# A fused cross-attention block: first loads in another order and packing, and the late key copies moved behind later masks

## The chip, the cores and the metric

The kernel runs on one core of a Trainium2 chip. The metric is device microseconds of one execution. The kernel before takes 201.45 us (median of three runs, 200.75 to 201.92).

## The reference

There are 16 batches of 256 query rows and 64 context rows, 128 channels, 16 heads of 8 channels. Cut to what matters:

```python
xq  = layer_norm(x, qn_w, qn_b)              # x: 16 x 256 x 128
ctx = layer_norm(context, cn_w, cn_b)        # context: 16 x 64 x 128
q = (xq @ q_w).reshape(B, N, H, D)
k, v = split((ctx @ kv_w).reshape(B, M, 2, H, D))
attn = where(mask, -max, einsum(q, k) * D ** -0.5)
out = einsum(softmax(attn), v).reshape(B, N, C) @ proj_w + proj_b
x = x + out
h = layer_norm(x, n2_w, n2_b)
return x + gelu(h @ fc1_w + fc1_b) @ fc2_w + fc2_b
```

## The kernel before, in words

**Tiles.** The 4096 rows of `x` are 32 tiles of 128 rows, two for a batch, and all lie in `xs`. The context is 8 tiles in `cs`. `w` holds all weights: the four projections in the columns below `W1`, the two layers of the feed-forward part behind.

**Order.** Every engine has a program written out by hand, and semaphores tie them together. There are three phases: a start (loads, statistics, all keys and values, queries of batches 0 to 2), the attention steps 0 to 15, and the feed-forward chunks. SP issues nearly all DMAs, in program order, and a wait in SP's program holds everything behind it.

**The start on VectorE.** It zeroes parts of `km` and `rsel` (L689, L692) and of `mc` (L695), waits for the context (`ld_c`), takes its statistics (L698) and its variance (L651 to L657). Then it waits for `ld_v`, which counts `vec` and `ident`, and goes on with `fcol`, `fold`, `inverse_std(0)`, the normalised context (L711), `wk`, the statistics of the first 8 tiles of `x`, `wq`, and so on without a pause. `inverse_std` needs seeds that ScalarE makes from the variance (L472, L474).

**The start on the others.** ScalarE spreads a 64 x 64 identity over rows of both `km` and of `rsel` (L466, three instructions) before anything else. GpSimd issues four small loads (`row`, `hsel`, `vsel`, `rsel`), then clears rows of the four `qm` with memsets (L350), and later scales `w1` (L356).

**One step i** on TensorE: the first two masked score groups of batch i; the transpose of the maxima of batch i+1; `scores_for_max(i+2)`, four groups, between which stand the other score groups of batch i and the query projection of batch i+3; then numerator and denominator of batch i-1 and the output projection of batch i-2. `scores_for_max(b)` waits for `km_done` (GpSimd has laid out the keys, L368) and for `qm_loaded`: a mask copy (L207) and a copy of the high query half (L281) by DMA. The lower and higher query halves go to `qs` by four more DMAs (L284). SP sends these as `slots(b)`, five DMAs, in step b-3. The mask of batch b goes by `next_mask(b)`, which waits until all scores of batch b-4 are made.

**Keys in quarters.** `khl` holds the keys of all batches as a high and a low part. `key_slots(n)` copies quarter n (batches 4n to 4n+3) to `ks` with four DMAs, two of each part (L272), and these raise `ks_loaded[n]` to 64. SP's order before is: quarter 0; slots 0 and 1; masks 2 and 3; slots 2; quarter 1; slots 3; mask 4; slots 4; quarter 2; mask 5; slots 5; quarter 3; mask 6; then slots and the next mask by turns.

**GpSimd in the steps.** `prepare(b)` waits until all scores of batch b-2 are made and then makes `km` for batch b+1 (L368) and `kbd` for batch b (L376); `prepare_v` and `project_bias` follow (L392, L362). `two(first)` does `prepare(first+1)` and `prepare(first+2)` with what belongs to them. Around its loop stands, in both kernels:

```python
two(2)
two(4)
pool.wait_ge(ks_loaded[2], 64)
pool.wait_ge(ks_loaded[3], 64)
with pool.Fori(0, (B - 8) // 2) as t:
    two(2 * t + 6)
```

Of the kernel before, what the change touches and what calls it, by code (L numbers as in the profile page):

```python
# [28 lines left out]
F32 = mybir.dt.float32  # L29
# [5 lines left out]
P = 128  # L35
# [20 lines left out]
NA = NT - 2 * CH  # L56

WQ, WK, WV, WP, W1, W2 = 0, C, 2 * C, 3 * C, 4 * C, 4 * C + HID
WCOLS = W2 + HID
# [5 lines left out]

def xattn_block(nc, x, ctx_in, mask, mask_t, weights, vecs, rows, ident_in, hsel_in, vsel_in,
                rsel_in, ident_m_in, out):
    stack = ExitStack()
    with stack:
# [3 lines left out]
        def sem(name):  # L73
# [5 lines left out]
        w = sb("w", [P, WCOLS], F32)  # L79
        vec = sb("vec", [P, 6 + KH], F32)  # L80
        row = sb("row", [P, 2, C], F32)
        ident = sb("ident", [P, P], F32)
        hsel = sb("hsel", [P, HG], F32)
        vsel = sb("vsel", [P, 2, R], F32)
        ident_m = sb("ident_m", [P, M], F32)
        rsel = sb("rsel", [P, NPAIR, P], F32R)
# [67 lines left out]

        ld_w, ld_f, ld_v, ld_c, ld_k, ld_t, ld_m = (
            sem("ld_w"), sem("ld_f"), sem("ld_v"), sem("ld_c"), sem("ld_k"), sem("ld_t"), sem("ld_m"))
        ld_x = [sem(f"ld_x{n}") for n in range(3)]
# [14 lines left out]
        qm_loaded = [sem(f"qm_loaded{p}") for p in range(4)]  # L172
        ld_i, ident_spread = sem("ld_i"), sem("ident_spread")
        zero_rsel, zero_km, zero_qm, ones_set = sem("zero_rsel"), sem("zero_km"), sem("zero_qm"), sem("ones_set")
# [69 lines left out]
        @block.sync  # L244
        def _(sp):

            for par in range(2):
                sp.sem_inc(yo_free[par], 16)
            sp.dma_start(ident_m[RM:P, :], ident_m_in).then_inc(ld_i, 16)
            sp.dma_start(cs[:, :, :], ctx_in).then_inc(ld_c, 16)  # L250
            sp.dma_start(xs[:, 0:XC[1], :], x[:, 0:XC[1], :]).then_inc(ld_x[0], 16)
            sp.dma_start(vec[:, :], vecs).then_inc(ld_v, 16)
            sp.dma_start(ident[:, :], ident_in).then_inc(ld_v, 16)
            sp.dma_start(mkw[:, :, :], mask).then_inc(ld_k, 16)
            sp.dma_start(mktw[:, :], mask_t).then_inc(ld_t, 16)
            sp.dma_start(w[:, 0:W1], weights[:, 0:W1]).then_inc(ld_w, 16)
            sp.dma_start(xs[:, XC[1]:XC[2], :], x[:, XC[1]:XC[2], :]).then_inc(ld_x[1], 16)
            sp.dma_start(w[:, W1:WCOLS], weights[:, W1:WCOLS]).then_inc(ld_f, 16)
            sp.dma_start(xs[:, XC[2]:XC[3], :], x[:, XC[2]:XC[3], :]).then_inc(ld_x[2], 16)

            def slot_rows(s):

                return slice(0, R) if s == 0 else slice(R + s - 1, P, G - 1)

            def key_slots(n):


                cols = slice(256 * n, 256 * n + 256)
                for part, done in enumerate((k_hi, k_split)):
                    sp.wait_ge(done, n // 2 + 1)  # L270
                    for s in (part, part + 2):
                        sp.dma_start(ks[slot_rows(s), :, cols].bitcast(F32), khl[:, part, cols].bitcast(F32))\  # L272
                          .then_inc(ks_loaded[n], 16)

            def slots(b, turn):


                for part, done in enumerate((qhi_done, qlo_done)):
                    sp.wait_ge(done, b + 1)
# [12 lines left out]
            for b in range(2):
                slots(b, b)
            for b in range(2, 4):
                copy_mask(sp, b, b)
            slots(2, 2)
            key_slots(1)
            slots(3, 3)

            def next_mask(b, turn):  # L300

                sp.wait_ge(t_mm, value(sp, 4 * b - 12))
                copy_mask(sp, b, turn)

            next_mask(4, 0)
            slots(4, 0)
            key_slots(2)
            next_mask(5, 1)
            slots(5, 1)
            key_slots(3)  # L310
            next_mask(6, 2)
            with sp.Fori(0, B // 4 - 2) as t:
                for e in range(6, 10):
                    slots(4 * t + e, e % 4)
                    next_mask(4 * t + e + 1, (e + 1) % 4)
            slots(B - 2, 2)
            next_mask(B - 1, 3)
            slots(B - 1, 3)

            ov = out.rearrange("b (t p) c -> p (b t) c", p=P)  # L320

            def store(j, par):
                first, ready = value(sp, CH * j), value(sp, j + 1)
                sp.wait_ge(y_done, ready)
                sp.dma_start(ov[:, ds(first, CH), :], yo[par][:, :, :]).then_inc(yo_free[par], 16)

            with sp.Fori(0, NCH // 2 - 1) as t:
                store(2 * t, 0)
                store(2 * t + 1, 1)
            store(NCH - 2, 0)  # L330

            for half in range(2):
                sp.wait_ge(y_done, NCH + half)
                t = CH // 2 * half
                sp.dma_start(ov[:, NT - CH + t:NT - CH + t + CH // 2, :], yo[1][:, t:t + CH // 2, :])\
                  .then_inc(yo_free[1], 16)

            sp.wait_ge(yo_free[0], 16 * (NCH // 2) + 16)
            sp.wait_ge(yo_free[1], 16 * (NCH // 2) + 32)
# [3 lines left out]
        def _(pool):  # L343
            pool.dma_start(row[:, :, :], rows.partition_broadcast(P)).then_inc(ld_m, 16)
            pool.dma_start(hsel[:, :], hsel_in).then_inc(ld_m, 16)
            pool.dma_start(vsel[:, :, :], vsel_in).then_inc(ld_m, 16)
            pool.dma_start(rsel[RX:RM, :, :], rsel_in.bitcast(F32R)).then_inc(ld_m, 16)

            for turn in range(4):
                nc.gpsimd.memset(qm[turn][RX:RM, :, :].rearrange("p g n -> p (g n)").bitcast(F32), 0.0)\  # L350
                    .then_inc(zero_qm, 1)

            pool.wait_ge(zero_qm, 4)
            pool.wait_ge(ld_f, 16)
            pool.wait_ge(ld_v, 32)
            nc.gpsimd.tensor_tensor(w1[:, :], w[:, W1:W1 + HID], vec[:, 4:5].to_broadcast([P, HID]), ALU.mult)\  # L356
                .then_inc(w1_done, 1)
            pool.wait_ge(ld_m, 64)

# [80 lines left out]
            def residual(j, par):  # L440
# [16 lines left out]
        def _(act):  # L457
# [3 lines left out]

            act.wait_ge(ld_i, 16)
            for every in (km[0][RM:P, :, :, :].rearrange("p g h m -> p (g h) m"),
                          km[1][RM:P, :, :, :].rearrange("p g h m -> p (g h) m"),
                          rsel[RM:P, :, :].rearrange("p j (e m) -> p (j e) m", m=M)):
                last = nc.scalar.activation(every, ident_m[RM:P, :].unsqueeze(1).to_broadcast([M, H, M]), ACT.Copy)  # L466
            last.then_inc(ident_spread, 1)
# [171 lines left out]
        def _(v):  # L639
# [57 lines left out]
            for u in range(NC):  # L697
# [3 lines left out]

            v.wait_ge(ld_v, 32)
            link(nc.vector.tensor_tensor(fcol[:, 0:1], vec[:, 1:2], vec[:, 0:1], ALU.subtract))
            nc.vector.tensor_scalar(fold[:, 0, :], ones[:, :], fcol[:, 0:1], 1.0 / C, ALU.mult, ALU.mult)\
                .then_inc(wfold_in, 1)
            inverse_std(0, 0, NC)

# [9 lines left out]
            nc.vector.tensor_scalar(wk[:, :], w[:, WK:WK + C], vec[:, 2:3], None, ALU.mult).then_inc(wready, 1)  # L717
            v.wait_ge(ld_x[0], 16)
            link(x_stats(0, XC[1]))

# [70 lines left out]
            for k in range(4):  # L791
                maxima(0, k, 0)
            v.wait_ge(ld_m, 64)
            v.wait_ge(pb_mm, 1)
# [106 lines left out]
        def _(pe):  # L901
            def mm(o, lhsT, rhs, start, stop, **kw):
                return nc.tensor.matmul(o, lhsT, rhs, start=start, stop=stop, **kw)  # L903

            pe.wait_ge(ld_v, 32)
            pe.wait_ge(ld_w, 16)
# [278 lines left out]
def constants():  # L1185
# [15 lines left out]

    return ident, hsel, vsel, rsel, np.eye(M, dtype=np.float32)

# [40 lines left out]
```

## Time and profile before

| | |
|---|---|
| median of three runs | 201.45 us |
| the profiled execution | 201.99 us |
| its span in the trace | 200.2 us |
| granted TensorE clock, mean | 0.982 of 2.4 GHz |
| TensorE matmul busy | 173.1 us |
| VectorE, ScalarE, GpSimd busy | 127.1, 120.7, 101.6 us |

The span is cut into 40 equal slices of 5 us on the page of the profile, with the busy share of each engine in tenths. The steps of the attention can be told apart by TensorE's first score matmul of each.

### The profile page before, as it was taken

To read this page: it belongs to the slowest core of one execution; us is meant where nothing else is said; L and a number is where in the kernel's file an instruction comes from. 1 tells how busy PE (TensorE), PEld (TensorE's weight loads), DVE (VectorE), ACT (ScalarE), POOL (GpSimd) and SP (SyncE) were. 2 spreads that over 40 slices of the span, in tenths; PEclk is the share of its full clock that TensorE was granted. 3 is DMA by queue.
4 is the path that set the end of the run, shared out by engine and by line. 5 is a ranking of instruction groups with operands and counts; after the bars stand their busy time and mean duration, and the time that the engine had idled before them with its cause. 6 is when DMAs were issued, how large, how long until landed. Compare 5 with 4: busy or idle time off the path is not lost.

```text
span 200.2 us, 4514 instructions
## 1 busy us (share of the span) xinstructions
PE 173.1 (86%) x1500; PEld 143.1 (72%) x1500; DVE 127.1 (64%) x350; ACT 120.7 (60%) x245; POOL 101.6 (51%) x86
## 2 busy tenths in 40 slices
PE   0045698979869999999999999889899999999984
PEld 0042478867667788777887778656788998999874
DVE  5589999946535796778867788658497434141111
ACT  6235668767717787777877766734888256336500
POOL 7502299588908777987779777320052022202200
PEclk9999799999969999999999999999999999999999
DMA  4997457565485546444536443000001011001112
GB/s 122 229 412 208 156 182 207 165 183 163 126 237 160 137 132 174 142 134 131 157 133 181 129 137 109 0 0 5 0 0 54 2 52 52 27 25 56 52 44 61
DMA packets 24112, 23.40 MB, mean 117 GB/s; under 512 B 2384, under 2 KB 22992, under 8 KB 23968
## 3 DMA queue, kind: packets, MB, share of 16 engines
q1 hardware_dynamic: 23936, 22.90, 38.5%
q0 software_dynamic: 160, 0.30, 0.9%
q8 instruction: 9, 0.15, 0.3%
q14 instruction: 7, 0.06, 0.1%
HBM read 4.32 MB, written 2.10 MB: 32 GB/s over the span
## 4 chain that ended last, share of the span: by engine, by line
PE 66%; DVE 16%; DMA 6%; SPq 5%; ACT 4%; issue 2%; DVEq 0%; ACTq 0%
PE bank L903 62%; DMA ident<-in_ident 4%; DVE stats L681 3%; DVE mc L751 2%; SPq L272 2%; DMA qm<-qhl 2%; PE bank L1106 2%; PE bank L936 1%; ACT pt L569 1%; SPq L284 1%; DVE allm L668 1%; PE bank L962 1%; DVE cn L711 1%; DVE mean L654 1%; DVE khl L737 1%
## 5 line engine op out<-in xcount | busy, mean ns | idle before, releaser
L751 DVE TENSOR_REDUCE mc<-bank 128x8 f32<-128x512 f32 x64 | 40.8, 680 | 5.2 <-PE bank L903 5.2
L368 POOL TENSOR_TENSOR km<-ks,hsel 32x1024 fp32r<-32x1024 f32 x16 | 30.1, 1883 | 27.5 <-PE bank L903 19.9
L569 ACT ACTIVATE pt<-bank 128x512 f32<-128x512 f32 x64 | 36.6, 598 | 5.5 <-PE bank L903 5.1
L903 PE MATMUL bank<-qs,kbd 128*128 128x256 f32 x128 | 34.7, 299 | 1.8 <-ACT vraw L549 0.6
L625 ACT ACTIVATE pt<-bank,b 128x512 f32<-128x512 f32 x32 | 21.7, 689 | 19.3 <-PE bank L903 19.2
L445 POOL TENSOR_TENSOR cs<-x,row 128x512 f32<-128x512 f32 x8 | 10.3, 1290 | 45.1 <-DVE cn L854 31.7
L903 PE MATMUL bank<-qm,rsel 128*128 128x256 f32 x128 | 32.5, 282 | 0.0
L903 PE MATMUL bank<-km,qm 128*128 128x256 f32 x128 | 28.0, 327 | 3.8 <-DMA qm<-qhl 2.6
L903 PEld LDWEIGHTS bank<-w,pt 128*128 128x128 f32 x256 | 29.7, 192 | 1.6 <-issue 1.0
L376 POOL TENSOR_TENSOR kbd<-ks,hsel 128x1024 fp32r<-128x1024 f32 x16 | 30.1, 1884 | 1.2 <-PE bank L903 1.2
L903 PE MATMUL bank<-w,pt 128*128 128x128 f32 x256 | 29.9, 275 | 0.9 <-DVE cn L854 0.9
L903 PEld LDWEIGHTS bank<-qs,kbd 128*128 128x128 f32 x128 | 24.5, 192 | 3.5 <-ACT pt L569 1.5
L903 PE MATMUL bank<-qs,w1hl 128*128 128x512 f32 x96 | 26.3, 409 | 0.8 <-DVE qs L846 0.8
L903 PEld LDWEIGHTS bank<-qm,rsel 128*128 128x128 f32 x128 | 24.6, 192 | 0.0
L903 PEld LDWEIGHTS bank<-km,qm 128*128 128x128 f32 x128 | 19.6, 196 | 6.2 <-issue 4.9
L903 PEld LDWEIGHTS bank<-qs,w1hl 128*128 128x128 f32 x96 | 16.8, 189 | 4.3 <-DVE qs L846 1.0
L759 DVE TENSOR_TENSOR x<-x,bank 128x256 f32 (+1 forms) x16 | 6.7, 420 | 18.0 <-PE bank L903 18.0
L854 DVE TENSOR_TENSOR cn<-bank,cs 128x512 f32<-128x512 f32 x7 | 4.8, 691 | 20.5 <-PE bank L903 20.5
L903 PE MATMUL bank<-pt,vbd 128*32 128x256 f32 x256 | 17.1, 385 | 0.4 <-DVE on L770 0.4
L903 PE MATMUL bank<-pt,vsel 128*32 128x256 f32 x256 | 16.8, 379 | 0.0
L515 ACT ACTIVATE lnd<-bank 128x256 f32<-128x256 f32 x16 | 6.1, 383 | 16.5 <-PE bank L903 14.5
L491 ACT ACTIVATE xn<-xs,shift,rstd 128x128 f32<-128x128 f32 (+1 forms) x32 | 14.1, 494 | 0.8 <-issue 0.5
(93 smaller groups left out, 269.6 us busy)
## 6 DMA issues: line engine op xcount, KB each, us to landing
qs<-qhl SPq DMA_DIRECT2D x64, 128.0 KB, 2.6
qm<-maskt SPq DMA_DIRECT2D x16, 256.0 KB, 3.3
ks<-khl SPq DMA_DIRECT2D x16, 128.0 KB, 2.8
qm<-qhl SPq DMA_DIRECT2D x16, 128.0 KB, 2.8
out<-cn SPq DMA_DIRECT2D x7, 256.0 KB, 2.3
xs<-in_x SPq DMA_DIRECT2D x2, 512.0 KB, 7.2
xs<-in_x SPq DMA_DIRECT2D x1, 1024.0 KB, 10.9
cs<-in_ctx SPq DMA_DIRECT2D x1, 512.0 KB, 3.7
```

Of the source, the lines that this page charges most:

```text
L368: nc.gpsimd.tensor_tensor(km[par][0:R, :, :, :], ks[0:R, :, ds(M * b, M)].bitcast(F32).unsqueeze(2).to_broadcast([R, G, HG, M]), hsel[0:R, ...
L376: nc.gpsimd.tensor_tensor(kbd[par][:, :, :, :], ks[:, :, ds(M * b, M)].bitcast(F32).unsqueeze(2).to_broadcast([P, G, HG, M]), hsel[:, :].u ...
L445: nc.gpsimd.tensor_tensor(x1b[par][:, :, :], x1[:, ds(CH * j, CH), :], row[:, 1:2, :].to_broadcast([P, CH, C]), ALU.add).then_inc(x1b_done, 1)
L491: last = nc.scalar.activation(xn[par][:, t, :], xs[:, ds(TB * b + t, 1), :].squeeze(1), ACT.Identity, bias=shift[:, ds(NC + TB * b + t, 1) ...
L515: nc.scalar.activation(lnd[:, :], nd[:, N:2 * N], ACT.Ln).then_inc(ln_done, 1)
L569: nc.scalar.activation(pt[par][:, 2 * k:2 * k + 2, :], t_bank[k % 2][:, :].rearrange("p (j n) -> p j n", j=2), ACT.Exp, scale=SCALE).then_ ...
L625: nc.scalar.activation(gl[par][:, k, :], s_bank[k][:, :], ACT.Gelu, bias=b1[:, k:k + 1])\
L681: last = nc.vector.bn_stats(stats[:, NC + t, :], xs[:, t, :])
L751: nc.vector.tensor_reduce(mc[par][:, t, RX + 8 * half:RX + 8 * half + 8], s_bank[k][:, :].rearrange("p (h m) -> p h m", m=M), AX.X, ALU.ma ...
L759: nc.vector.tensor_tensor(x1[:, ds(TB * b, TB), :], x1[:, ds(TB * b, TB), :], pj[:, 0:N].rearrange("p (t c) -> p t c", t=TB), ALU.subtract ...
L854: nc.vector.tensor_tensor(yo[par][:, :, :], t_bank[par][:, :].rearrange("p (t c) -> p t c", t=CH), x1b[par][:, :, :], ALU.add).then_inc(y_ ...
L903: return nc.tensor.matmul(o, lhsT, rhs, start=start, stop=stop, **kw)
```

## The change

- **Loads.** The separate small constants `vec`, `ident`, `hsel` and `vsel` become one array `consts` of 206 columns, loaded with one DMA on SP. The 64 x 64 identity is no longer loaded; ScalarE takes it from `ident`, so its spreading waits for `consts`. SP's order is now context, constants, projection weights, first part of `x`, the two masks, second part of `x`, feed-forward weights, last part of `x`, `row`. Each of the three parts of `x` lies contiguously in HBM.
- **GpSimd** begins with the memsets; its only load left, `rsel`, waits for the first part of `x` and gets a semaphore of its own (`ld_s`), on which TensorE waits before `scores_for_max(0)`. `row` is awaited later.
- **Statistics.** The statistics of `x` tiles 0 to 3 move ahead of `inverse_std(0)`; those of tiles 4 to 7 stay behind `wk`.
- **Key copies.** Quarters 2 and 3 are no longer sent after slots 4 and 5. Their high pairs go between mask and slots of batches 6 and 8, their low pairs between mask and slots of batches 7 and 9. SP's loop is written out.

```diff
+            sp.dma_start(consts[:, :], consts_in).then_inc(ld_v, 16)
+            sp.dma_start(w[:, 0:W1], weights[:, 0:W1]).then_inc(ld_w, 16)
+            sp.dma_start(xs[:, 0:XC[1], :], x_group(0)).then_inc(ld_x[0], 16)
             sp.dma_start(mkw[:, :, :], mask).then_inc(ld_k, 16)
             sp.dma_start(mktw[:, :], mask_t).then_inc(ld_t, 16)
-            sp.dma_start(w[:, 0:W1], weights[:, 0:W1]).then_inc(ld_w, 16)
...
+            sp.dma_start(row[:, :, :], rows).then_inc(ld_m, 16)
...
-            next_mask(4, 0)
-            slots(4, 0)
-            key_slots(2)
-            next_mask(5, 1)
-            slots(5, 1)
-            key_slots(3)
-            next_mask(6, 2)
-            with sp.Fori(0, B // 4 - 2) as t:
-                for e in range(6, 10):
-                    slots(4 * t + e, e % 4)
-                    next_mask(4 * t + e + 1, (e + 1) % 4)
-            slots(B - 2, 2)
-            next_mask(B - 1, 3)
-            slots(B - 1, 3)
+            for b in range(4, B):
+                next_mask(b, b % 4)
+                if 6 <= b < 10:
+                    key_slots(2 + (b - 6) // 2, (b % 2,))
+                slots(b, b % 4)
...
-            pool.dma_start(row[:, :, :], rows.partition_broadcast(P)).then_inc(ld_m, 16)
-            pool.dma_start(hsel[:, :], hsel_in).then_inc(ld_m, 16)
-            pool.dma_start(vsel[:, :, :], vsel_in).then_inc(ld_m, 16)
-            pool.dma_start(rsel[RX:RM, :, :], rsel_in.bitcast(F32R)).then_inc(ld_m, 16)
...
             pool.wait_ge(zero_qm, 4)
+            pool.wait_ge(ld_x[0], 16)
+            pool.dma_start(rsel[RX:RM, :, :], rsel_in.bitcast(F32R)).then_inc(ld_s, 16)
...
-            act.wait_ge(ld_i, 16)
+            act.wait_ge(ld_v, 16)
...
                 .then_inc(wfold_in, 1)
+            v.wait_ge(ld_x[0], 16)
+            x_stats(0, XC[1] // 2)
             inverse_std(0, 0, NC)
...
-            v.wait_ge(ld_x[0], 16)
-            link(x_stats(0, XC[1]))
+            link(x_stats(XC[1] // 2, XC[1]))
```

## Rows read from the trace of the kernel before

**Rows 1.** Page, busy tenths of VectorE in 40 slices
```profile
DVE  5589999946535796778867788658497434141111
```

**Rows 2.** Chain that ended last, in order: start us, us, what
```profile
3.12 7.52 DMA ident<-in_ident
...
52.96 3.87 DMA qm<-qhl
```

**Rows 3.** Timeline of the start: start us, us, engine line, work [idle before]
```profile
0.90 0.61 SPq L249 DMA_DIRECT2D ident_m<-in_ident_m  x1
1.06 1.28 DVE L689 TENSOR_SCALAR km<-ones 32x1024 fp32r<-32x1024 f32 x2
...
1.56 0.56 SPq L250 DMA_DIRECT2D cs<-in_ctx  x1
...
3.03 2.00 ACT L466 ACTIVATE km<-ident_m 64x1024 fp32r<-64x1024 f32 x2 [0.98 <-DMA ident_m<-in_ident_m]
...
4.26 3.62 POOL L350 MEMSET qm<- 32x1024 f32 x4
...
4.93 1.04 ACT L466 ACTIVATE rsel<-ident_m 64x1024 fp32r<-64x1024 f32 x1
...
5.32 1.65 DVE L698 BATCH_NORM_STATS2 stats<-cs 128x6 f32<-128x128 f32 x8 [1.71 <-DMA cs<-in_ctx]
...
7.37 0.54 DVE L654 TENSOR_SCALAR mean<-mean 128x8 f32<-128x8 f32 x1
...
10.66 0.16 DVE L703 TENSOR_TENSOR fcol<-vec 128x1 f32<-128x1 f32 x1 [2.53 <-DMA ident<-in_ident]
...
15.13 1.03 POOL L356 TENSOR_TENSOR w<-w,vec 128x512 f32<-128x512 f32 x1 [7.25 <-DMA w<-in_weights]
15.25 0.94 DVE L654 TENSOR_SCALAR mean<-mean 128x8 f32<-128x8 f32 x1
```

**Rows 4.** Timeline around 34 us, VectorE beside GpSimd
```profile
34.39 0.75 POOL L392 TENSOR_TENSOR vbd<-vraw,vsel 128x256 f32<-128x256 f32 x1
...
34.57 0.60 DVE L654 TENSOR_SCALAR mean<-mean 128x24 f32<-128x24 f32 x1
```

**Rows 5.** Windows: busy us of the engines, granted clock, DMA share, GB/s
```profile
5.00:6.00 1.00, 0.00 (x0) 0.00 (x0) 0.68 (x4) 0.97 (x2) 1.00 (x2) 1.00 1.11 176
...
10.00:11.00 1.00, 0.00 (x0) 0.00 (x0) 0.31 (x2) 0.00 (x0) 0.00 (x0) 1.00 1.07 391
```

**Rows 6.** Timeline, steps 2 to 4: key copies and TensorE
```profile
48.09 4.12 SPq L272 DMA_DIRECT2D ks<-khl  x4
...
53.07 0.37 PE L903 MATMUL bank<-qs,kbd 128*128 128x256 f32 x1
...
57.05 1.22 PE L903 MATMUL bank<-km,qm 128*128 128x256 f32 x4 [2.58 <-DMA qm<-qhl]
...
63.43 0.37 PE L903 MATMUL bank<-qs,kbd 128*128 128x256 f32 x1
```

**Rows 7.** Windows, the clock after that wait, columns as above
```profile
59.50:60.00 0.50, 0.50 (x5) 0.50 (x4) 0.00 (x0) 0.42 (x2) 0.00 (x0) 0.52 0.56 197
```

**Rows 8.** Timeline, steps 5 and 6: keys, queries, masks
```profile
69.72 0.37 PE L903 MATMUL bank<-qs,kbd 128*128 128x256 f32 x1
...
73.33 1.88 POOL L368 TENSOR_TENSOR km<-ks,hsel 32x1024 fp32r<-32x1024 f32 x1 [1.38 <-PE bank L903]
...
74.73 2.54 SPq L284 DMA_DIRECT2D qs<-qhl  x4
...
77.45 0.73 PE L903 MATMUL bank<-km,qm 128*128 128x256 f32 x4
77.50 0.66 SPq L207 DMA_DIRECT2D qm<-maskt  x1
```

**Rows 9.** Copies that write ks, 50 to 62 us; page, DMA issues of qm
```profile
DMA to landing us min/median/max: 2.3/2.6/4.0
...
qm<-qhl SPq DMA_DIRECT2D x16, 128.0 KB, 2.8
```

More of the change, by code:

```diff
@@ L56 @@
 NA = NT - 2 * CH
+NVEC = 6 + KH
+NCONST = P + NVEC + HG + 2 * R
 WQ, WK, WV, WP, W1, W2 = 0, C, 2 * C, 3 * C, 4 * C, 4 * C + HID
@@ L63, in ds, with xattn_block @@
     return bass.ds(start, size)
-def xattn_block(nc, x, ctx_in, mask, mask_t, weights, vecs, rows, ident_in, hsel_in, vsel_in,
-                rsel_in, ident_m_in, out):
+def xattn_block(nc, x, ctx_in, mask, mask_t, weights, consts_in, rows, rsel_in, out):
     stack = ExitStack()
@@ L79, in xattn_block @@
         w = sb("w", [P, WCOLS], F32)
-        vec = sb("vec", [P, 6 + KH], F32)
+        consts = sb("consts", [P, NCONST], F32)
+        ident = consts[:, 0:P]
+        vec = consts[:, P:P + NVEC]
+        hsel = consts[:, P + NVEC:P + NVEC + HG]
+        vsel = consts[:, P + NVEC + HG:NCONST].rearrange("p (a r) -> p a r", a=2)
         row = sb("row", [P, 2, C], F32)
[L82 to L85, printed above, removed]
         rsel = sb("rsel", [P, NPAIR, P], F32R)
@@ L152, in xattn_block @@
         misc = bank[7]
-        ld_w, ld_f, ld_v, ld_c, ld_k, ld_t, ld_m = (
-            sem("ld_w"), sem("ld_f"), sem("ld_v"), sem("ld_c"), sem("ld_k"), sem("ld_t"), sem("ld_m"))
+        ld_w, ld_f, ld_v, ld_s, ld_c, ld_k, ld_t, ld_m = (
+            sem("ld_w"), sem("ld_f"), sem("ld_v"), sem("ld_s"), sem("ld_c"), sem("ld_k"), sem("ld_t"), sem("ld_m"))
         ld_x = [sem(f"ld_x{n}") for n in range(3)]
@@ L172, in xattn_block @@
         qm_loaded = [sem(f"qm_loaded{p}") for p in range(4)]
-        ld_i, ident_spread = sem("ld_i"), sem("ident_spread")
+        ident_spread = sem("ident_spread")
         zero_rsel, zero_km, zero_qm, ones_set = sem("zero_rsel"), sem("zero_km"), sem("zero_qm"), sem("ones_set")
@@ L248, in _, with x_group, key_slots @@
                 sp.sem_inc(yo_free[par], 16)
-            sp.dma_start(ident_m[RM:P, :], ident_m_in).then_inc(ld_i, 16)
+            def x_group(n):
+                first, last = (0, *XC[1:])[n], XC[n + 1]
+                return x[first * P * C:last * P * C].rearrange("(p t c) -> p t c", p=P, c=C)
             sp.dma_start(cs[:, :, :], ctx_in).then_inc(ld_c, 16)
-            sp.dma_start(xs[:, 0:XC[1], :], x[:, 0:XC[1], :]).then_inc(ld_x[0], 16)
-            sp.dma_start(vec[:, :], vecs).then_inc(ld_v, 16)
-            sp.dma_start(ident[:, :], ident_in).then_inc(ld_v, 16)
+            sp.dma_start(consts[:, :], consts_in).then_inc(ld_v, 16)
+            sp.dma_start(w[:, 0:W1], weights[:, 0:W1]).then_inc(ld_w, 16)
+            sp.dma_start(xs[:, 0:XC[1], :], x_group(0)).then_inc(ld_x[0], 16)
             sp.dma_start(mkw[:, :, :], mask).then_inc(ld_k, 16)
             sp.dma_start(mktw[:, :], mask_t).then_inc(ld_t, 16)
-            sp.dma_start(w[:, 0:W1], weights[:, 0:W1]).then_inc(ld_w, 16)
-            sp.dma_start(xs[:, XC[1]:XC[2], :], x[:, XC[1]:XC[2], :]).then_inc(ld_x[1], 16)
+            sp.dma_start(xs[:, XC[1]:XC[2], :], x_group(1)).then_inc(ld_x[1], 16)
             sp.dma_start(w[:, W1:WCOLS], weights[:, W1:WCOLS]).then_inc(ld_f, 16)
-            sp.dma_start(xs[:, XC[2]:XC[3], :], x[:, XC[2]:XC[3], :]).then_inc(ld_x[2], 16)
+            sp.dma_start(xs[:, XC[2]:XC[3], :], x_group(2)).then_inc(ld_x[2], 16)
+            sp.dma_start(row[:, :, :], rows).then_inc(ld_m, 16)
             def slot_rows(s):
                 return slice(0, R) if s == 0 else slice(R + s - 1, P, G - 1)
-            def key_slots(n):
+            def key_slots(n, parts=(0, 1)):
                 cols = slice(256 * n, 256 * n + 256)
-                for part, done in enumerate((k_hi, k_split)):
-                    sp.wait_ge(done, n // 2 + 1)
+                for part in parts:
+                    sp.wait_ge((k_hi, k_split)[part], n // 2 + 1)
                     for s in (part, part + 2):
@@ L300, in next_mask @@
             def next_mask(b, turn):
-                sp.wait_ge(t_mm, value(sp, 4 * b - 12))
+                sp.wait_ge(t_mm, 4 * b - 12)
                 copy_mask(sp, b, turn)
-            next_mask(4, 0)
-            slots(4, 0)
-            key_slots(2)
-            next_mask(5, 1)
-            slots(5, 1)
-            key_slots(3)
-            next_mask(6, 2)
-            with sp.Fori(0, B // 4 - 2) as t:
-                for e in range(6, 10):
-                    slots(4 * t + e, e % 4)
-                    next_mask(4 * t + e + 1, (e + 1) % 4)
-            slots(B - 2, 2)
-            next_mask(B - 1, 3)
-            slots(B - 1, 3)
+            for b in range(4, B):
[3 more added lines that the diff above has]
+                slots(b, b % 4)
             ov = out.rearrange("b (t p) c -> p (b t) c", p=P)
@@ L353, in _ @@
             pool.wait_ge(zero_qm, 4)
+            pool.wait_ge(ld_x[0], 16)
+            pool.dma_start(rsel[RX:RM, :, :], rsel_in.bitcast(F32R)).then_inc(ld_s, 16)
             pool.wait_ge(ld_f, 16)
-            pool.wait_ge(ld_v, 32)
+            pool.wait_ge(ld_v, 16)
             nc.gpsimd.tensor_tensor(w1[:, :], w[:, W1:W1 + HID], vec[:, 4:5].to_broadcast([P, HID]), ALU.mult)\
                 .then_inc(w1_done, 1)
-            pool.wait_ge(ld_m, 64)
             def project_bias(b):
@@ L447, in residual @@
                     row[:, 1:2, :].to_broadcast([P, CH, C]), ALU.add).then_inc(x1b_done, 1)
+            pool.wait_ge(ld_m, 16)
             residual(0, 0)
@@ L465, in _ @@
                           rsel[RM:P, :, :].rearrange("p j (e m) -> p (j e) m", m=M)):
-                last = nc.scalar.activation(every, ident_m[RM:P, :].unsqueeze(1).to_broadcast([M, H, M]), ACT.Copy)
+                last = nc.scalar.activation(every, ident[RM:P, RM:P].unsqueeze(1).to_broadcast([M, H, M]), ACT.Copy)
             last.then_inc(ident_spread, 1)
@@ L700, in _ @@
             variance(stats, 0, NC)
-            v.wait_ge(ld_v, 32)
+            v.wait_ge(ld_v, 16)
             link(nc.vector.tensor_tensor(fcol[:, 0:1], vec[:, 1:2], vec[:, 0:1], ALU.subtract))
@@ L792, in _ @@
                 maxima(0, k, 0)
-            v.wait_ge(ld_m, 64)
+            v.wait_ge(ld_m, 16)
             v.wait_ge(pb_mm, 1)
@@ L903, in mm @@
                 return nc.tensor.matmul(o, lhsT, rhs, start=start, stop=stop, **kw)
-            pe.wait_ge(ld_v, 32)
+            pe.wait_ge(ld_v, 16)
             pe.wait_ge(ld_w, 16)
@@ L1038, in _ @@
             pe.wait_ge(zero_rsel, 1)
+            pe.wait_ge(ld_s, 16)
             for k in range(4):
@@ L1177, in _, with by_group @@
             chunk_steps(pe, mlp, 1)
+def by_group(tiles):
+    return np.concatenate([tiles[:, XC[n]:XC[n + 1], :].reshape(-1) for n in range(3)])
 def slot_row(p):
@@ L1200, in constants @@
                 rsel[H * part + 2 * j + e, j, M * e:M * e + M] = 1
-    return ident, hsel, vsel, rsel, np.eye(M, dtype=np.float32)
+    return ident, hsel, vsel, rsel
 def by_partition(rows, tiles):
@@ L1229 @@
                      *a["fc1_b"].reshape(KH, P)], axis=1)
-    rows = np.stack([a["proj_b"], a["fc2_b"]])
-    ident, hsel, vsel, rsel, ident_m = constants()
-    arrays = {"x": by_partition(a["x"], NT), "ctx": by_partition(a["ctx_1024"], NC), "mask": mask, "mask_t": mask_t, "weights": weights, "vecs": vecs, "rows": rows,
-              "ident": ident, "hsel": hsel, "vsel": vsel, "rsel": rsel,
-              "ident_m": ident_m}
+    rows = np.broadcast_to(np.stack([a["proj_b"], a["fc2_b"]]), (P, 2, C))
+    ident, hsel, vsel, rsel = constants()
+    consts = np.concatenate([ident, vecs, hsel, vsel.reshape(P, 2 * R)], axis=1)
+    arrays = {"x": by_group(by_partition(a["x"], NT)), "ctx": by_partition(a["ctx_1024"], NC), "mask": mask, "mask_t": mask_t,
+              "weights": weights, "consts": consts, "rows": rows, "rsel": rsel}
     arrays = {k: np.ascontiguousarray(v) for k, v in arrays.items()}
```

## The prediction

> **What bounds the kernel now.** I read the page's slices first, then the chain that ended last, then the timeline of the start and of steps 2 to 6. The slices show VectorE nearly full from the third slice to the eighth [rows 1]: the start, up to about 36 us, hangs on VectorE's program, which runs without a gap once it has its constants. Before that it idles: the chain holds 7.52 us for `ident`, from its issue to its landing [rows 2], and 2.53 us of that are plain idle time in front of `fcol` [rows 3]. After the start TensorE is the bound. An undisturbed step is 6.29 us long, from the first score matmul of step 4 to that of step 5 [rows 6, 8]. Step 3 is 10.36 us long, from 53.07 to 63.43 [rows 6], because `scores_for_max(5)` waits 2.58 us for the query copy of batch 5. That copy stood on SP behind the four copies of quarter 2, which were issued from 48.09 to 52.21 [rows 6], and then took 3.87 us [rows 2] where the median is 2.8 [rows 9]. The rest of step 3's excess, 4.07 - 2.58 = 1.5 us, is mainly the clock: the granted clock is half in the window before 60 us [rows 7], so 1.2 of 2.4 GHz, after TensorE had idled.
>
> **Start, without side effects.** The context is issued second, at 1.56, and VectorE begins on it at 5.32 [rows 3], 3.76 us later. Now it is first, at about 0.90: 4.66, a gain of 0.66. The constants (105 KB) follow it directly, so the idle 2.53 before `fcol` goes. Together 3.2 us. What is late next? Statistics and variance end 2.8 us after the context is there (5.32 to the end of L657, by the rows of L698 and L654 and the three short ones behind), so at 7.5; `fcol` and `fold` take 0.4, four statistics 0.8 (half of 1.65), which makes 8.7. The seeds need ScalarE, whose three spreads take 3.04 us [rows 3] and now begin with the constants at about 5.1: they end at 8.1, and the seeds are ready at 8.6. That hides. The first part of `x` is needed at 7.9. Behind the context lie 0.89 MB with it; at 391 GB/s it lands at 7.0, at 176 GB/s at 9.7 [rows 5]. The slow window is one in which GpSimd's loads and the tiny constants ran beside it; both are gone, so I take no wait, and keep 1.9 us as the bound. The moved statistics are the same work, and cost nothing as such. `rsel` is issued by GpSimd after 7 us and wanted by TensorE some 15 us later; `row` is wanted later still. The projection weights lie ahead of `x` and cost nothing more. Everything from there to step 2 hangs on the same VectorE program and moves with it, the SP queue too.
>
> **Start, the memsets.** GpSimd's four memsets stood at 4.26 to 7.88, behind four DMA issues. With these gone they begin at about 0.9, beside VectorE's three zeroing instructions (1.28 for two, the third alike) [rows 3]. This is not free. A small TENSOR_SCALAR at 7.37 took 0.54 and ended with the last memset; one at 15.25 took 0.94 and ended with GpSimd's `w1` at 16.16 [rows 3]; one at 34.57 took 0.60 and ended with GpSimd's `vbd` [rows 4]. So such an instruction waits for the running GpSimd instruction to end. If the two engines alternate and GpSimd is first, three memsets of 0.9 and 2.0 us of zeroing come before the 0.55 for `mc`: VectorE is free at about 6.1, 1.5 us after the context. If VectorE is first, two memsets come between: 0.7 late. If VectorE keeps hold from one instruction to the next it is 0, if all four memsets go first 2.4. I take 1.1, the middle of the two alternating orders, since the rows show waits of one whole instruction. The Trainium skill ("SBUF — State Buffer", section "Who interferes with whom") states the rule: a two-port VectorE instruction such as `tensor_scalar` and a GpSimd instruction lock a shared pair of ports for the whole instruction, whichever is first. By it the loss would be at least that of one memset for each time GpSimd gets in, which speaks against the moved memsets; without it the start would gain the full 3.2.
>
> So the start gains 3.2 - 1.1 = 2.1 us, bounds 0.5 and 3.2.
>
> **Step 3.** Quarter 2 no longer stands between slots 4 and mask 5, so slots 5 go out when the queries are ready, at about 51.1 on the old time axis; the copy takes 2.8 [rows 9] and lands at 53.9, just before `scores_for_max(5)` would run (1.2 us into the step). The gain is the whole excess, 4.07 us.
>
> **The pairs behind masks 6, 7 and 8.** Each adds two issues of 0.6 us to SP. With five issues for the slots and one mask the queue then has 5.0 us of work in a step of 6.3, and the slots still wait for their queries, not for SP. But the transfers lie nearer to the query copy. If each of three became as slow as the one of 3.87 instead of 2.8, with some 0.5 us of slack, 1.7 us would be lost. I take 0.3, as one pair and not four copies lies ahead; below zero there is nothing to win, since no copy of these steps is sped up.
>
> **The wait that the change makes.** GpSimd waits for quarter 3 as a whole before its loop, so before `prepare(7)`, which lays out the keys of batch 8. Until now quarter 3 was there long before. `prepare(7)` ran at 73.33, as soon as the scores of batch 5 were made, and `scores_for_max(8)` used its result at 77.45 [rows 8]. Now the low pair of quarter 3 is issued behind slots 8 and mask 9. Slots 8 can't go sooner: their queries are made in step 5. On the old axis slots 8 end at 77.27 and the mask takes 0.66 [rows 8], to 78.0; the second copy of the pair is issued at 78.6 and lands 2.6 us later [rows 9], at 81.2. Then the layout runs 1.88 us, to 83.1. TensorE, in order, stands at `scores_for_max(8)` from 77.45: 5.7 us. Behind it wait all its later work in step 6, and through that ScalarE, VectorE and SP. With landings of 2.3 to 4.0 [rows 9] the wait is 5.4 to 7.1. The clock falls again: plus the 1.5 us of step 3. Cost 7.2, bounds 6.9 and 8.6. It happens once; from then on quarter 3 is there, and GpSimd's next layout has again to wait only for TensorE. Nor does the idle time come back, since the steps behind are TensorE's own 6.3 us.
>
> **Sum.** -2.1 - 4.1 + 0.3 + 7.2 = +1.3 us. The span of 200.2 becomes 201.5, and the profiled time 201.99 becomes 203.3. The median of the runs lies 0.5 below the profiled time, so in the median 201.45 + 1.3, about 202.8 us.
>
> **Rivals.**
> - *The memsets cost nothing* (VectorE is through before they hold it, or they yield). For it: in the old start VectorE's context wait left 1.7 us, which could swallow a short delay. Against it: the three waits above. Start 3.2, so +0.2: 201.6 us, not slower than before. It decides the sign of what can be measured: with a start gain over 2.4 the change is not slower by more than 1.0 us. Chance 0.25.
> - *More than that*: also `w1` no longer falls on the variance (0.94 instead of 0.17), and the pair lands in 2.3 us. Start 4.0, new wait 6.9 with the clock, no loss at the pairs: -1.2, 200.3 us. Chance 0.10.
> - *The key wait doesn't bite*, as the pair would be issued sooner than I read. Then only gains remain: -2.1 - 4.1 + 0.3 = -5.9, 195.5 us. Against it: program order on SP and the untouched wait on GpSimd. Chance 0.02.
> - *The start gives nearly nothing*: the first part of `x` comes at the slow rate or all memsets go first (start 0.5), and copies are slow (1.0 and 8.0): +4.4, 205.9 us. Against it: the slow rate had company that is gone. Chance 0.13.
> - The forecast, start gain 1.5 to 2.7: chance 0.50, own range 202.0 to 203.8 us.
>
> **Chances.** About 0.5%, 1.0 us, is what a measurement of this kernel can tell from no change. Faster by more: 0.12. Within: 0.33, the first rival and the lower edge of the forecast. Slower by more: 0.55. The range of 8 in 10 goes from 200.9 to 204.8 us; it leaves out the fast cases and the worse half of the slow one.
>
> **What would show it.** In the new profile: VectorE starts on the context at 5.3 to 6.2 us rather than 4.7, with its zeroing instructions stretched; `fcol` has no DMA wait; no wait for a query copy in step 3; and one wait of GpSimd for the copy into `ks`, near 70 us, with TensorE idle for 5 to 7 us and the half clock after it. The prediction is wrong if TensorE has no such gap in step 6, or if `cn` is normalised less than 1 us or more than 3 us sooner than now.

## The result, and the profile after

The changed kernel takes 207.63 us (median of four runs, 206.56 to 208.41) against 201.38 us: 1.031 times as long, 95% interval 1.025 to 1.036. It is slower, as forecast, but by 6.2 us and not by 1.3, and outside the range. The profiled execution took 207.28 us, its span is 205.5 us against 200.2, so the two traces hold 5.3 us of the difference. Medians and ranges in this document are of all runs, but the ratios and their 95% intervals only of those within 1.5% of the fastest run of the same kernel (in experiment 1 that is two of four, and its profile is of one left out).

The start of each attention step (TensorE's first score matmul of a batch) shows where it went:

| step | starts before | starts after | length before | length after | change of the length |
|---|---|---|---|---|---|
| 0 | 33.04 | 30.28 | 6.31 | 6.27 | 0.0 |
| 1 | 39.35 | 36.55 | 7.05 | 9.72 | +2.7 |
| 2 | 46.40 | 46.27 | 6.67 | 6.63 | 0.0 |
| 3 | 53.07 | 52.90 | 10.36 | 6.33 | -4.0 |
| 4 | 63.43 | 59.23 | 6.29 | 6.32 | 0.0 |
| 5 | 69.72 | 65.55 | 6.37 | 7.27 | +0.9 |
| 6 | 76.09 | 72.82 | 6.45 | 14.83 | +8.4 |
| 7 | 82.54 | 87.65 | 6.28 | 6.31 | 0.0 |

The start gains 2.8 us, and the lengths add 8.0: 5.2 us of the 5.3.

First the timeline of the start (columns as in [rows 3]):

```profile
0.76 5.25 POOL L341 MEMSET qm<- 32x1024 f32 x4 [0.29 <-POOLq L1237]
...
1.06 2.62 DVE L682 TENSOR_SCALAR km<-ones 32x1024 fp32r<-32x1024 f32 x2
...
3.71 1.41 DVE L685 TENSOR_SCALAR rsel<-ones 32x1024 fp32r<-32x1024 f32 x1
...
5.59 1.57 DVE L691 BATCH_NORM_STATS2 stats<-cs 128x6 f32<-128x128 f32 x8
...
9.76 1.11 DVE L706 TENSOR_SCALAR cn<-cs,mean,rstd 128x128 f32<-128x128 f32 x4
```

The zeroing takes 4.0 us beside the memsets where it took 2.0 [rows 3], the memsets 5.25 us where they took 3.62. The two engines alternate: their instructions end by turns, GpSimd's at 1.70, 3.14 and 4.57 us, VectorE's at 2.25, 3.68 and 5.12. VectorE begins on the context at 5.59, inside the predicted 5.3 to 6.2. The idle time in front of `fcol` is gone, and `cn` is normalised 1.9 us sooner with four statistics more done.

Then step 1, in the timeline of the changed kernel:

```profile
33.10 0.71 PE L897 MATMUL bank<-km,qm 128*128 128x256 f32 x4 [0.53 <-issue]
...
33.68 0.69 DVE L745 TENSOR_REDUCE mc<-bank 128x8 f32<-128x512 f32 x1 [0.46 <-PE bank L897]
...
35.29 1.91 POOL L360 TENSOR_TENSOR km<-ks,consts 32x1024 fp32r<-32x1024 f32 x1 [2.33 <-PE bank L897]
...
35.36 1.94 DVE L669 TENSOR_TENSOR shift<-allm,shift 128x24 f32<-128x24 f32 x1
...
39.57 0.41 PE L956 MATMUL bank<-consts,mc 128*128 128x128 f32 x2 [1.83 <-DVE mc L745]
```

and the same pair of instructions in the kernel before:

```profile
37.74 0.18 DVE L676 TENSOR_TENSOR shift<-allm,shift 128x24 f32<-128x24 f32 x1
...
38.11 1.88 POOL L368 TENSOR_TENSOR km<-ks,hsel 32x1024 fp32r<-32x1024 f32 x1 [2.27 <-PE bank L903]
```

The VectorE instruction makes the last of the scales and shifts with which `x` is normalised. It took 0.18 us and was through 0.2 us before GpSimd began its layout of the keys, `km`. Now it starts 0.07 us behind `km`, takes 1.94 us and ends 0.10 us after it. The maxima behind it are late, TensorE waits 1.83 us for them, and its granted clock is then 0.50 from 40 to 43 us, so 1.2 of 2.4 GHz. In front of it stands a query copy: TensorE stands still for 0.53 us before 33.10. The row names no releaser, but the high query half of batch 2 landed at 33.01, 4.8 us after its issue; before, that copy took 4.2 us and nothing waited for it. VectorE then waits 0.46 us for TensorE. The page and its list of DMA issues show that copies have become slower; these are the lines of the kernel before and of the changed one:

```profile
q1 hardware_dynamic: 23936, 22.90, 38.5%
...
qs<-qhl SPq DMA_DIRECT2D x64, 128.0 KB, 2.6
qm<-maskt SPq DMA_DIRECT2D x16, 256.0 KB, 3.3
```

```profile
q1 hardware_dynamic: 23856, 23.05, 46.0%
...
qs<-qhl SPq DMA_DIRECT2D x64, 128.0 KB, 3.1
qm<-maskt SPq DMA_DIRECT2D x16, 256.0 KB, 3.7
```

The first line of each has packets, MB and the time of the packets as a share of the span of 16 DMA engines; the others end with the median us from issue to landing. The bytes differ by under 1%, but the time of the packets grows from 38.5% of 200.2 us to 46.0% of 205.5 us, so from 77.1 to 94.5 us. I call this product the DMA time below.

Last, steps 5 and 6 of the changed kernel:

```profile
67.72 0.74 PE L897 MATMUL bank<-km,qm 128*128 128x256 f32 x4 [0.76 <-DMA qm<-qhl]
...
72.82 0.36 PE L897 MATMUL bank<-qs,kbd 128*128 128x256 f32 x1
...
74.03 0.64 SPq L208 DMA_DIRECT2D qm<-maskt  x1
...
74.71 1.27 SPq L277 DMA_DIRECT2D ks<-khl  x2
...
78.98 1.90 POOL L360 TENSOR_TENSOR km<-ks,consts 32x1024 fp32r<-32x1024 f32 x1 [11.26 <-DMA ks<-khl]
...
81.12 1.22 PE L897 MATMUL bank<-km,qm 128*128 128x256 f32 x4 [6.89 <-POOL km L360]
```

Here is the predicted wait: mask 9, the low pair of quarter 3, its landing, GpSimd's layout, and TensorE idle for 6.89 us in front of `scores_for_max(8)`. The four matmuls behind it take 1.22 us instead of 0.73 [rows 8]: the granted clock is 0.50 from 78 to 84 us.

### The profile page after: what moved, and what is told of

Same layout as the page of the kernel before. It is cut to its first block, busy times and chain, and to the rows that moved or that the text cites. A ratio compares the mean times of both kernels' runs of the same rounds, so it can differ in the third digit from the quotient of the medians.

```text
span 205.5 us, 4483 instructions
## 1 busy us (share of the span) xinstructions
PE 175.6 (85%) x1500; PEld 144.8 (70%) x1500; DVE 130.5 (64%) x350; ACT 121.0 (59%) x245; POOL 99.9 (49%) x83
## 4 chain that ended last, share of the span: by engine, by line
PE 72%; DVE 14%; ACT 6%; DMA 3%; issue 2%; POOL 1%; SPq 1%; POOLq 0%; ACTq 0%; DVEq 0%
PE bank L897 67%; PE bank L930 2%; DMA qm<-qhl 2%; PE bank L1101 2%; DMA ks<-khl 2%; PE bank L956 1%; DVE km L682 1%; DVE mc L745 1%; ACT pt L562 1%; DVE shift L669 1%; DVE cn L706 1%; POOL km L360 1%; ACT xn L484 1%; DVE stats L674 1%; DVE stats L691 1%
## 5 line engine op out<-in xcount | busy, mean ns | idle before, releaser
L360 POOL TENSOR_TENSOR km<-ks,consts 32x1024 fp32r<-32x1024 f32 x16 | 30.4, 1903 | 36.6 <-DMA ks<-khl 19.0
L897 PE MATMUL bank<-qs,kbd 128*128 128x256 f32 x128 | 35.3, 303 | 1.5 <-ACT vraw L542 0.6
L897 PE MATMUL bank<-km,qm 128*128 128x256 f32 x128 | 28.8, 334 | 8.6 <-POOL km L360 6.9
L897 PE MATMUL bank<-qm,rsel 128*128 128x256 f32 x128 | 33.2, 286 | 0.0
L368 POOL TENSOR_TENSOR kbd<-ks,consts 128x1024 fp32r<-128x1024 f32 x16 | 30.5, 1905 | 1.3 <-PE bank L897 1.3
L897 PEld LDWEIGHTS bank<-km,qm 128*128 128x128 f32 x128 | 20.3, 202 | 10.9 <-issue 9.7
L897 PEld LDWEIGHTS bank<-qs,kbd 128*128 128x128 f32 x128 | 25.2, 197 | 3.1 <-ACT pt L562 1.0
L897 PEld LDWEIGHTS bank<-qm,rsel 128*128 128x128 f32 x128 | 25.1, 196 | 0.0
L897 PE MATMUL bank<-pt,consts 128*32 128x256 f32 x256 | 16.8, 379 | 0.0
```

The lines of the kernel that those rows point to most:

```text
L360: nc.gpsimd.tensor_tensor(km[par][0:R, :, :, :], ks[0:R, :, ds(M * b, M)].bitcast(F32).unsqueeze(2).to_broadcast([R, G, HG, M]), hsel[0:R, ...
L368: nc.gpsimd.tensor_tensor(kbd[par][:, :, :, :], ks[:, :, ds(M * b, M)].bitcast(F32).unsqueeze(2).to_broadcast([P, G, HG, M]), hsel[:, :].u ...
```

## Experiments

My theory after the result has three causes. GpSimd waits for a quarter that it doesn't need yet (step 6). VectorE's last scales meet GpSimd's layout (step 1). And copies got slower, for a reason still to be found. The rival for each: the loss belongs to the new order of the copies, and moves on when one wait is taken away. "Before" was run on the same chip beside each group; ratios are to it.

**1. The wait where it is needed.**

```diff
             pool.wait_ge(ks_loaded[2], 64)
-            pool.wait_ge(ks_loaded[3], 64)
-            with pool.Fori(0, (B - 8) // 2) as t:
+            with pool.Fori(0, 2) as t:
                 two(2 * t + 6)
+            pool.wait_ge(ks_loaded[3], 64)
+            with pool.Fori(0, 2) as t:
+                two(2 * t + 10)
```

> The changed kernel, with GpSimd's wait for quarter 3 moved from the front of its loop to the front of the pass that lays out the first keys of that quarter (batch 12); the loop is cut in two for it. Theory A (step 6 is long, 14.8 us, only because GpSimd waits for a quarter that it doesn't yet need): TensorE's step 6 falls to 6.3 to 6.8 us, the time falls by 8 us to about 199.5 us. Theory B (the copies themselves are in the way, and the wait moves to a query copy or to the layout of batch 12): step 6 stays above 9 us or a later step takes its place, the time falls by under 4 us.

200.42 us (197.58 to 200.64), ratio 0.987 (0.977 to 0.998). Step 6 is 6.39 us long, and no step behind it exceeds 6.4 up to step 13 (step 14 takes 6.7 in every profile). The layout of the keys of batch 8 no longer waits for a copy; the timeline shows it 3.6 us into the step:

```profile
76.60 1.26 SPq L277 DMA_DIRECT2D ks<-khl  x2
...
78.32 1.90 POOL L360 TENSOR_TENSOR km<-ks,consts 32x1024 fp32r<-32x1024 f32 x1 [1.31 <-PE bank L899]
```

Theory A holds: 8.4 us of step 6 hang on the place of one wait. The pair of copies is still there, and holds nobody.

**2. The layout behind the scales.**

```diff
+            pool.wait_ge(scales_ready, 2)
             prepare(2, 0)
```

> The changed kernel, with one wait added on GpSimd: before it lays out the keys of batch 3 it waits until VectorE has made the last scales of x (0.3 us of waiting at most by the trace). Theory A (step 1 is long, 9.7 us, because a VectorE instruction with both inputs in SBUF met GpSimd's layout and stood 1.94 us, and the clock fell behind it): that instruction takes 0.18 us again, step 1 falls to 7.0 us, the time falls by 2.5 us to about 205 us. Theory B (step 1 is held by the slower copies of the queries of batch 3): the instruction gets short, but step 1 stays above 9 us and the time stays at 207.6 us.

208.38 us (206.25 to 209.08), ratio 1.036 (1.031 to 1.041): no gain. The instruction takes 0.18 us again, and step 1 falls only from 9.72 to 8.32 us. TensorE now waits elsewhere in it:

```profile
35.76 0.18 DVE L670 TENSOR_TENSOR shift<-allm,shift 128x24 f32<-128x24 f32 x1
...
36.51 0.56 SPq L286 DMA_DIRECT2D qm<-qhl  x1
...
40.66 0.71 PE L898 MATMUL bank<-km,qm 128*128 128x256 f32 x4 [2.04 <-issue]
```

The query copy of batch 3 is issued at 36.51, takes 4.1 us and lands at 40.57, just before that matmul; in the kernel before, the same copy took 2.8. So neither theory holds as written. The meeting of the two instructions is real, as Theory A has it. But a slow copy stands right behind it and the time stays, as Theory B has it, though step 1 ends under B's 9 us.

**3 and 4. Each half of the change alone.** The edits are the hunks of the change: 3 has the new loads, constants and statistics with SP's old order of the key copies, 4 has the new order of the key copies in the kernel before.

> The changed kernel's loads, statistics and constants, with the key copies in SP's old order. Theory A (the start gains 2.8 us by step 0 and loses nearly all of it in step 1): about 201.3 us, no change against before; step 3 is long as before (10.4 us), step 6 short. Theory B (the loss in step 1 belongs to the key order): step 1 is 7.0 us and the time is about 198.6 us.

> The kernel before, with the key copies of quarters 2 and 3 in the changed order only. Theory A (the parts add up: step 3 gains 4.0, one query copy behind a pair loses 0.9, step 6 loses 8.4): +5.3 us, about 206.7 us. Theory B (part of step 6's loss is the fall of steps that only the new start brings): +3 us or less.

The start alone: 201.11 us, ratio 0.998 (0.994 to 1.002), no difference. Its step 1 is 9.84 us long, so this loss belongs to the new start and not to the keys. Step 3 is 8.29 us, not 10.4: TensorE waits 1.79 us for the query copy, and its granted clock stays at 1.00. The keys alone: 208.49 us, ratio 1.034 (1.030 to 1.039), 6.65 us above the kernel before (201.84 beside it) and not 5.3. Step 3 is 6.30 us, step 5 is 7.31, step 6 is 16.01:

```profile
82.68 1.21 PE L894 MATMUL bank<-km,qm 128*128 128x256 f32 x4 [7.03 <-POOL km L359]
```

Here step 6 costs 9.6 us and not 8.4, since the granted clock stays at 0.50 up to 88 us, over 5 us of TensorE's work instead of 3. The ratios of the two halves add up to that of the whole (-0.2% and +3.4% against +3.1%); the steps don't quite, as each half shortens step 3. The late query copy of step 5 comes with the key pairs, in a kernel whose other copies are as fast as before.

**5 and 6. The place of the tiles.** The new constants are one tile of 824 bytes a partition, 832 with padding to 32; the tiles that it replaces, with their padding, took 1120. All tiles behind lie 288 bytes lower. `qhl`, `qs` and `qm` started at multiples of 256 bytes and start 224 bytes past one now. Experiment 5 puts a gap into the changed kernel, 6 puts one into the kernel before. Both gaps lie in front of `xn`, so they move only the tiles behind it. By the same count `khl`, `ks` and `maskt`, which lie in front of the gaps, start 32 bytes past a multiple in the kernel before and at a multiple in the changed one. So experiment 6 is the cleaner of the two: against the kernel before it moves the tiles behind the gap and nothing else.

```diff
# 5, the changed kernel
+        sb("gap", [P, 8], F32)
         xn = [sb(f"xn{p}", [P, TB, C], F32) for p in range(2)]
# 6, the kernel before
+        sb("gap", [P, 56], F32)
         xn = [sb(f"xn{p}", [P, TB, C], F32) for p in range(2)]
```

> The changed kernel with an unused tile of 32 bytes a partition in front of the working tiles, so that the query tiles (qhl, qs, qm) start again at multiples of 256 bytes, as they did before; in the changed kernel they start 224 bytes past one. Theory A (the new packing of the constants moved these tiles, and copies from SBUF to SBUF got slower by it: 3.1 against 2.6 us, the DMA queue's share 46.0% against 38.5%; the late query copy of batch 2 is what let VectorE's last scales meet GpSimd's layout): the share falls to 38 to 40%, the qs copies to 2.6 us, the instruction of 1.94 us takes 0.18, step 1 falls from 9.7 to 7.1 us, step 5 from 7.3 to 6.6, step 6 from 14.8 to 14.2 us; the time falls by 4 us to about 203.5 us. Theory B (the copies are slower since they meet more traffic, and the tiles' place has no part): share, steps and time stay.

> The kernel before with an unused tile of 224 bytes a partition in front of the working tiles, so that the query tiles start 224 bytes past a multiple of 256; nothing else differs. Theory A: the queue's share rises from 38.5 to about 46%, the qs copies to 3.1 us, step 1 or step 3 grows by 1 us or more, the time rises by 1 to 4 us. Theory B: nothing changes, 201.4 us.

The changed kernel with its query tiles at multiples of 256: 205.54 us, ratio 1.020 (1.013 to 1.027). The lines are from its page and its timeline:

```profile
q1 hardware_dynamic: 23856, 23.05, 37.6%
...
qs<-qhl SPq DMA_DIRECT2D x64, 128.0 KB, 2.7
...
36.24 0.18 DVE L670 TENSOR_TENSOR shift<-allm,shift 128x24 f32<-128x24 f32 x1
```

The DMA time is 76.3 us, near the 77.1 of the kernel before, and step 1 falls from 9.72 to 7.16 us, with no other edit. Step 6 stays at 14.90, against what I expected. The median falls by 2 us and not by 4, and the ratio's interval overlaps that of the changed kernel a little. In this profile step 0 also starts later (31.87 against 30.28), in part because VectorE waited 0.38 us for the first part of `x`; the rest is not explained.

The kernel before with the same tiles moved off: 206.47 us, ratio 1.024 (1.016 to 1.031), for 224 bytes that nobody reads.

```profile
q1 hardware_dynamic: 23936, 22.90, 46.2%
...
39.44 1.88 POOL L369 TENSOR_TENSOR km<-ks,hsel 32x1024 fp32r<-32x1024 f32 x1 [2.15 <-PE bank L904]
39.50 1.93 DVE L677 TENSOR_TENSOR shift<-allm,shift 128x24 f32<-128x24 f32 x1
...
43.70 0.41 PE L963 MATMUL bank<-ident,mc 128*128 128x128 f32 x2 [1.81 <-DVE mc L752]
```

Its DMA time is 94.4 us, and its step 1 is 10.03 us instead of 7.05. The whole pattern of the changed kernel's step 1 (the stretched instruction, TensorE's wait of 1.8 us) has been made in the old kernel by moving tiles alone. The first link shows too: the query copy of batch 2 took 4.2 us before, 4.8 in the changed kernel, 3.9 in experiment 5 and 4.6 in experiment 6. And it is no accident of one profile: without the wait of experiment 2, the instruction takes 1.92 to 1.94 us in all four profiles with these tiles 224 bytes past (the changed kernel, experiments 1, 3 and 6) and 0.18 us in all three with them at multiples (the kernel before, 4 and 5). The cause of Theory A holds in both directions; its price in experiment 5 does not. Why a start off 256 makes the copies slower is not shown.

**7 and 8. The mends together.** 7 is the changed kernel with the edits of 1, 2 and 5. 8 adds:

```diff
+            pool.wait_ge(zero_rsel, 1)
             for turn in range(4):
                 nc.gpsimd.memset(qm[turn][RX:RM, :, :]
```

> The changed kernel with three mends: query tiles at multiples of 256 bytes, GpSimd's wait for quarter 3 in front of the pass that needs it, GpSimd's layout of the keys of batch 3 behind VectorE's last scales. Theory A (the three causes account for the loss): steps 1 to 14 take 6.2 to 7.1 us each, the time is 201.4 - 2.8 - 4.0 + 0.3 = about 195 us. Theory B (something else is late behind them): above 198 us.

> The same with a fourth mend: GpSimd's first memsets wait until VectorE's zeroing instructions are done. Theory A (VectorE's zeroing is stretched by the memsets from 2.0 to 4.0 us and the start loses about 0.9 us by it): VectorE begins on the context at 4.8 instead of 5.6 us, and the time falls by 0.4 to 0.9 us against the kernel with three mends. Theory B (the start hangs on the landing of the first part of x, at 8.4 us): VectorE begins sooner on the context, waits for x, and the time stays within 0.3 us.

Three mends: 195.73 us, ratio 0.972 (0.965 to 0.979). Steps 1 to 14 take 6.0 to 7.1 us. This beats both kernels, and the causes account for the loss. What the wait of experiment 2 is still worth with the tiles at multiples was not measured: in experiment 5 the instruction is short without it. Four mends: 196.38 us, ratio 0.976 (0.968 to 0.984), no better. At the start the engines no longer stretch each other, and `x` is waited for instead:

```profile
1.06 1.28 DVE L687 TENSOR_SCALAR km<-ones 32x1024 fp32r<-32x1024 f32 x2
...
3.12 3.60 POOL L343 MEMSET qm<- 32x1024 f32 x4 [2.65 <-DVE rsel L690]
4.44 1.65 DVE L696 BATCH_NORM_STATS2 stats<-cs 128x6 f32<-128x128 f32 x8 [0.83 <-DMA cs<-in_ctx]
...
7.63 0.87 DVE L679 BATCH_NORM_STATS2 stats<-xs 128x6 f32<-128x128 f32 x4 [0.23 <-DMA xs<-in_x]
```

VectorE is 1.15 us sooner on the context and 0.75 sooner on `cn` (9.01 against 9.76), yet step 0 starts at 30.76, against 30.86 with three mends. Where the 0.75 us goes is open: the wait for `x` is already in the 9.01, and step 0 started anywhere from 29.66 to 31.98 in the profiles of kernels with this start.

**9 to 12. What the key order is worth, and other places of the tiles.** All four are kernel 7: again as it was, with SP's old key order, and with a gap of 64 or 160 bytes instead of 32 (query tiles 32 or 128 bytes past a multiple of 256).

> The kernel with three mends once more, on the chip of the following three, as their base: 195.7 us.

> The kernel with three mends, with the key copies in SP's old order. Theory A (what the new key order is worth, once GpSimd doesn't wait for it, is the long step 3 of the old order): step 3 takes 9 to 10.4 us instead of 6.3, the time is 3 to 4 us above the kernel with three mends. Theory B (the faster start and the aligned copies shorten step 3 anyway): within 1 us of it.

> The kernel with three mends, with the query tiles 32 bytes past a multiple of 256. Theory A (any place off the multiple costs the same, as at 224): the DMA queue's share rises from 40 to 47%, the time rises by 0.5 to 2 us. Theory B (only some places cost): share and time stay.

> The same, with the query tiles 128 bytes past a multiple of 256. Theory A: as at 32 bytes. Theory B: the share stays at 40% and the time at that of the kernel with three mends, so that half of 256 is enough.

| kernel | us | ratio to before | DMA queue's share | DMA time, us | qs copies, us |
|---|---|---|---|---|---|
| 7 again | 195.61 | 0.976 (0.970 to 0.982) | 40.3% | 77.7 | 2.7 |
| old key order | 198.14 | 0.984 (0.976 to 0.993) | 39.2% | 77.5 | 2.7 |
| 32 bytes past | 198.93 | 0.990 (0.985 to 0.994) | 48.0% | 93.7 | 3.2 |
| 128 bytes past | 196.01 | 0.978 (0.971 to 0.985) | 44.2% | 85.6 | 2.9 |

The old key order has its long step 3 again, 10.45 us, with a wait as in [rows 6]:

```profile
54.36 0.74 PE L910 MATMUL bank<-km,qm 128*128 128x256 f32 x4 [2.44 <-DMA qm<-qhl]
```

That is 4.1 us more than the 6.31 of kernel 7 again. Step 5 gives 0.8 back (6.30 against 7.09), and in the medians 2.5 us are left, with intervals that overlap. So the long step 3 is shown, its price of 3 to 4 us is not. Of the places, 32 bytes past a multiple costs nearly as much DMA time as 224 (16 us against 17 or 18), and 128 about half of it (8 us). In time, 32 bytes cost 3.3 us, more than the 2 forecast, though step 1 is short there (7.24 us, with the wait of experiment 2); 1.6 us of it stand in the profile before step 0. The 0.4 us of 128 bytes are inside the scatter. So it is not all or nothing, and neither theory as written holds for 128.

The Trainium skill ("DMA: Bandwidth & Descriptors", section "How a descriptor splits into AXI transactions") says that a descriptor which starts off a 256-byte boundary is fetched from the boundary below, and that the unused bytes before its start still cost transfer beats. By its way of counting, as an estimate, a row of 1 KB then takes five transactions instead of four. That a start off 256 costs agrees with the runs (76.3 against 94.5 us of DMA time). As an estimate from that section, with its beats of 32 bytes, a row of 1 KB takes 32 beats aligned, 33 at 32 past, 36 at 128 and 39 at 224. This doesn't agree with the order measured: 32 bytes past cost nearly as much as 224, and twice as much as 128. Nor did a place 32 bytes past cost anything that shows where `khl`, `ks` and `maskt` had it: the DMA time is 77.1 us in the kernel before and 76.3 in experiment 5. This was not followed up.

## Why the prediction was wrong

- **"Everything from there to step 2 hangs on the same VectorE program and moves with it, the SP queue too": the step that failed.** The start gained 2.8 us by step 0 and had 0.1 left at step 2 (46.27 against 46.40). Step 1 did not move with VectorE's program: it hung on a query copy and on a meeting of VectorE with GpSimd. I costed the joined constants by their load and didn't ask where the tiles behind them come to lie. The copies between tiles became slower, the query copy of batch 2 took 4.8 us instead of 4.2, and an instruction that had started 0.37 us ahead of GpSimd's layout met it and took 1.94 us instead of 0.18. Experiments 5 and 6 show this. Cost: 2.7 us, in no term of the sum and in no rival.
- **The new wait**: the mechanism was right in every link, the size was off, 8.4 against 7.2 us. The clock cost the 1.5 us that I took, but the wait is 6.89 instead of 5.7. From the start of step 6 the second copy was issued at the predicted time, but it landed 3.2 us later and not 2.6. GpSimd then took 0.4 us from the landing to its instruction and TensorE 0.24 us behind it, and I had put both at nothing. The 2.6 was the median of the copies between 50 and 62 us [rows 9]. Slower tiles are at most a small part: the wait is 6.69 us with them mended (step 6: 14.90) and 7.03 in the keys alone (16.01).
- **The pairs**: 0.3 taken, 0.9 measured, inside the bound of 1.7. It fell on one of three steps, and not always: of the ten profiles with the new key order, step 5 takes 6.9 to 7.3 us in seven and 6.3 in three (experiments 5, 7 and 8), and kernel 7 showed both (6.30 and 7.09). What decides it is open, so the size is in part luck.
- **Step 3**: -4.07 predicted, -4.03 measured.
- **The start**: 2.1 predicted, 2.8 measured, inside its bounds. The memsets and the zeroing alternate, as taken; VectorE lost 1.15 us on the context (5.59 against the 4.44 of experiment 8), nearly the value taken. The 3.2 was too low by some 0.5 us: the context was there at 4.44 and not at 4.66, and from the start of the context's statistics to the end of the variance it took 2.49 us instead of 2.81, as no memset runs beside the variance now. Some luck may be in it: other profiles with this start put step 0 up to 1.7 us later.
- **The sign and the rivals**: the forecast side held. The rival that a free port would save the start was refuted by the zeroing of 4.0 us, and its price hardly counted (experiment 8). The rival nearest to the result was the fourth, 205.9 us. Its prices for the pairs and the wait (1.0 and 8.0) came close to the measured 0.9 and 8.4, but its reason, a start that gains only 0.5, was not what happened. The range failed by the missing term: with 2.7 more, the sum is 4.0 us, beyond the upper edge, and the mis-sized wait brings 5.2. The wait alone would have stayed inside.

## What to carry to other kernels

When a change adds, drops or joins a tile, look at where the tiles behind it start. A shift by some bytes changed the typical time of the copies between them from 2.6 to 3.1 us, and a kernel full of such copies lost 2.4% by it. Before a copy is delayed, look for the first wait on it, not the first use: GpSimd waited for quarter 3 four batches ahead of need, and with that one wait moved the changed kernel went from 3.1% slower than the one before to 1.3% faster. And an instruction that is through 0.2 us before another engine's long one has no margin: here a copy that came 0.5 us late cost it the whole of the other, 1.9 us.

## What the runs showed of the hardware that I had not expected

- Copies of 1 KB rows from SBUF to SBUF took 3.1 us instead of 2.6 to land, and the DMA time rose from 77.1 to 94.4 us, with the tiles 224 bytes past a multiple of 256. It was 93.7 us at 32 bytes past, 85.6 at 128, and 76.3 to 77.7 at multiples.
- A VectorE tensor-tensor instruction of 24 elements a partition, both inputs in SBUF, stood 1.94 us beside a GpSimd instruction of 1.91 that had begun 0.07 us before. VectorE's zeroing instructions and GpSimd's memsets alternated instruction by instruction, 4.0 us for 2.0 and 5.25 for 3.62.
- The start of step 0 varied by over 2 us between profiles with the same start. In some of them the two matmuls of the first query projection took 0.67 us, in others 1.19; this was not followed up.
